# Four attentions with softmax on one core: the attention-value product of a four-head group in one step

## What was changed

A number of steps `avs` is given to each attention in place of the slots of a group, `gs` (4 for 512 keys, 2 for 256 keys), and it is 1. The product of a group is one step that runs over all key tiles, in the last slot of the next group. The matmuls, their operands, the waits ahead of the first of them and the signal behind the last are the same ones.

```diff
@@ class Att @@
         self.lead = 2 * self.gs + 1
+        self.avs = 1
@@ body @@
         if s >= a.gs:
-            out.append(("AV", n, (s // a.gs - 1, s % a.gs)))
+            out += [("AV", n, (s // a.gs - 1, x)) for x in range(a.avs) if (x + 1) * a.gs // a.avs - 1 == s % a.gs]
         elif n > lo:
             p = att(n - 1)
-            out += [("AV", n - 1, (NG - 1, x)) for x in range(p.gs) if x * a.gs // p.gs == s]
+            out += [("AV", n - 1, (NG - 1, x)) for x in range(p.avs) if (x + 1) * a.gs // p.avs - 1 == s]
@@ moe0_steps @@
-    out = [("loadres", B - 1, None)] + [("AV", B - 1, (NG - 1, p)) for p in range(att(B - 1).gs)]
+    out = [("loadres", B - 1, None)] + [("AV", B - 1, (NG - 1, p)) for p in range(att(B - 1).avs)]
@@ moe1_steps @@
-    out = [("loadres", n, None)] + [("AV", n, (NG - 1, p)) for p in range(att(n).gs)]
+    out = [("loadres", n, None)] + [("AV", n, (NG - 1, p)) for p in range(att(n).avs)]
@@
-GROUP = count(("AV", "f.down", "m1.y"), lambda st: st[0] != "AV" or st[2][1] == att(st[1]).gs - 1)
+GROUP = count(("AV", "f.down", "m1.y"), lambda st: st[0] != "AV" or st[2][1] == att(st[1]).avs - 1)
@@
 def group(n, g):
-    return GROUP[("AV", n, (g, att(n).gs - 1))]
+    return GROUP[("AV", n, (g, att(n).avs - 1))]
@@ tensor engine, step AV @@
-                    for t in range(t0 * a.kt // a.gs, (t0 + 1) * a.kt // a.gs):
+                    for t in range(t0 * a.kt // a.avs, (t0 + 1) * a.kt // a.avs):
                         for hh in range(GH):
...
-                    if t0 == a.gs - 1:
+                    if t0 == a.avs - 1:
                         last.then_inc(av_filled, 1)
```

## The computation

```
x += tanh(g)*att0(layernorm(x), ctx, ctx)     # 512 keys
x += tanh(g)*moe0(layernorm(x))               # 8 experts, top 1
z  = layernorm(x)
y  = ln(z + att1(z, z, z))                    # 256 keys
y  = ln(y + att2(y, ctx, ctx))                # 512 keys
x += tanh(g)*ln(y + relu(y@fc1+b1)@fc2+b2)
z  = layernorm(x)                             # att3, 256 keys, causal, rotary
u  = z + att3(rmsnorm(z));  x += tanh(g)*(u + moe1(rmsnorm(u)))

att(q,k,v): softmax(q k^T / sqrt(8)) v, for each of 16 heads
```

## Where the time went without the edit

| | |
|---|---|
| times of 2 runs | 1484.44 and 1513.96 us, median 1499.2 us |
| profiled execution | 1495.84 us, span 1494.1 us, mean granted clock 0.922 |
| PE busy | 1324.2 us (89%), 8424 instructions |
| PE weight load busy | 651.4 us (44%) |
| VectorE (DVE) busy | 889.0 us (60%) |
| ScalarE (ACT) busy | 694.6 us (46%) |
| GpSimd (POOL) busy | 305.0 us (20%) |
| AV matmuls (L1413) | 3072 instructions, 258.1 us busy, mean 407 ns |
| row maxima on DVE (L1086, L1090) | 768 of 0.69 us, 511.3 us busy |
| chain that ended last | PE 53%, issue 24%, POOLq 9%, DVE 6%, DMA 4%, ACT 2% |

### Profiler output for the unedited kernel

How to read it: one execution, slowest core, us unless ns; L and a number is a source line. 1 busy time by engine, 2 the same in 40 slices (tenths; PEclk the granted TensorE clock), 3 DMA queues, 4 the chain that set the end, 5 groups by cost and what they waited for, 6 DMA issues and landing times.

```text
span 1494.1 us, 25336 instructions
## 1 busy us (share of the span) xinstructions
PE 1324.2 (89%) x8424; PEld 651.4 (44%) x8424; DVE 889.0 (60%) x1922; ACT 694.6 (46%) x1064; POOL 305.0 (20%) x896
## 2 busy tenths in 40 slices
PE   3999999889999997989889998878888888879998
PEld 1344445434444443444334443434455556534333
DVE  2788788534444434666568867768475866533333
ACT  1466766623334333655546655545333333423333
POOL 3222331100001002323323223212132322100000
PEclk9999999979999996888879999999889989989999
DMA  6555544110102202454544543423233333120010
GB/s 184 163 147 152 154 142 139 48 28 0 36 8 67 67 22 76 142 152 147 168 129 142 156 141 95 147 83 112 70 108 108 119 97 117 62 54 24 18 29 14
DMA packets 163175, 144.40 MB, mean 97 GB/s; under 512 B 11739, under 2 KB 136931, under 8 KB 163043
## 3 DMA queue, kind: packets, MB, share of 16 engines
q1 hardware_dynamic: 163046, 142.79, 32.5%
HBM read 79.05 MB, written 62.91 MB: 95 GB/s over the span
## 4 chain that ended last, share of the span: by engine, by line
PE 53%; issue 24%; POOLq 9%; DVE 6%; DMA 4%; ACT 2%; DVEq 1%; SPq 1%; POOL 0%; PEldq 0%; ACTq 0%
PE e_ps L1494 8%; PE av_ps L1501 7%; PE e_ps L1395 6%; PE av_ps L1413 6%; PE s_ps L1361 4%; DMA Qst<-mrow 3%; PE av_ps L1575 3%; PE e_ps L1564 3%; PE s_ps L1367 3%; PE e_ps L1565 3%; PE misc L1347 3%; POOLq L863 2%; POOLq L836 2%; PE misc L1428 1%; DVE nmax L1090 1%
## 5 line engine op out<-in xcount | busy, mean ns | idle before, releaser
L922 ACT ACTIVATE prob<-e_ps 128x1024 f32<-128x1024 f32 (+1 forms) x384 | 378.9, 988 | 289.8 <-PE e_ps L1395 216.2
L1086 DVE TENSOR_REDUCE nmax<-s_ps 128x1 f32<-128x512 f32 x512 | 338.0, 687 | 102.2 <-PE s_ps L1361 101.2
L1395 PE MATMUL e_ps<-Qst,Kst 75*128 75x256 bf16 x1408 | 248.4, 291 | 25.4 <-DMA Qst<-mrow 18.5
L1413 PE MATMUL av_ps<-prob,Vx 128*32 128x256 f32 (+1 forms) x3072 | 258.1, 407 | 8.8 <-ACT FB L995 6.4
L1090 DVE TENSOR_REDUCE nmax<-s_ps 128x2 f32<-128x512 f32 x256 | 173.4, 688 | 132.1 <-PE s_ps L1367 70.4
L1361 PE MATMUL s_ps<-Kst,Qst 72*128 72x512 bf16 x512 | 208.8, 411 | 34.7 <-DVE nmax L1086 29.7
L1395 PEld LDWEIGHTS e_ps<-Qst,Kst 75*128 75x128 bf16 x1408 | 139.6, 103 | 92.2 <-DMA Qst<-mrow 25.5
L1205 DVE TENSOR_TENSOR prob<-prob,s_ps 128x512 f32<-128x512 f32 x128 | 87.8, 686 | 147.3 <-ACT prob L972 146.5
L972 ACT ACTIVATE prob<-e_ps,b 128x512 f32<-128x512 f32 x128 | 87.9, 687 | 147.1 <-PE e_ps L1494 146.4
L1367 PE MATMUL s_ps<-Kst,Qst 72*128 72x256 bf16 x512 | 129.8, 309 | 17.5 <-DVE nmax L1090 17.1
L1494 PE MATMUL e_ps<-FB,wbig 128*128 128x512 f32 x256 | 136.9, 626 | 0.0
(11 more groups left out here) (179 smaller groups left out, 1637.3 us busy)
## 6 DMA issues: line engine op xcount, KB each, us to landing
q_parts<-qp SPq DMA_DIRECT2D x96, 192.0 KB, 2.4
k_parts<-kp SPq DMA_DIRECT2D x48, 384.0 KB, 3.4
Qst<-q_parts SPq DMA_DIRECT2D x128, 144.0 KB
Kst<-k_parts SPq DMA_DIRECT2D x64, 288.0 KB
k_parts<-kp SPq DMA_DIRECT2D x48, 192.0 KB, 2.4
Kst<-k_parts SPq DMA_DIRECT2D x64, 144.0 KB
ctxT<-in_ctxT SPq DMA_DIRECT2D x16, 256.0 KB, 4.9
wbig<-in_w SPq DMA_DIRECT2D x16, 256.0 KB, 4.8
```

The costliest lines, as they stand in the source:

```text
L922: act.activation(dst, src, ACT.Exp).then_inc(e_drained, 1)
L1086: ve.tensor_reduce(nmax[:, g, u, h % GH:h % GH + 1], s_ps[:, u, :], AX.X, ALU.max, negate=True).then_inc(s_drained, 1)
L1395: last = pe.matmul(o, Ks[0:KROWS, par, h, t * P:t * P + P], Qst[0:KROWS, par, h, :], start=True, stop=not a.rope)
L1413: last = pe.matmul(av_ps[VW * hh:VW * hh + VW, SQ - w:SQ], Vx[:, par, t, h, :], prob[:, place, off * SQ:off * SQ + w], start=(t == 0), sto ...
```

## Timing with the edit

The kernel now needs 1.1% more time.

The changed kernel takes 1509.9 us, the median of 11 runs (1498.5 to 1518.4), against 1502.9 us for the kernel before (10 runs beside them, 1484.4 to 1534.1). The ratio is 1.011, 95% interval 1.007 to 1.016: slower by about one per cent (it is more than the 1.005 of the two medians because executions far above the fastest of their kernel are left out of it). The profiled execution took 1516.42 us, its span is 1514.6 us, 20.5 us longer than before. The medians lie only 7.0 us apart, so the traces show the loss larger than it is on average.

What follows compares the result with a forecast made beforehand. TensorE was taken to set the pace in the attentions, busy 138.75 of 150 us in attention 0. Savings of 42 + 13 = 55 us, half let through as 25 to 30 us, gave 1472 us, range 1438 to 1508 us.

Steps and rivals of the forecast that it cites:

- half of the saved TensorE time would come through: Whole kernel: of 55 us of TensorE time saved in the attentions, 25 to 30 us would shorten the kernel.
- the clock would stay up: All attentions: the terms summed to 1472 us include none for a fall of TensorE's granted clock.
- The burst: AV product of a 512-key group: 1.93 us in one run against 2.28 us in four pieces, about 0.35 us less.
- VectorE-bound: Plain slots without AV: about 1.0 us of TensorE work, under VectorE's 1.35 us of row maxima, so VectorE sets the pace.
- VectorE did idle for want of scores around the burst: During the 1.93 us burst: VectorE has one 0.69 us reduction, then idles some 1.2 us, with only two score banks.
- The end of a group's product kept its slot: Signal behind a group's last AV piece: stays in its slot, so nothing downstream moves.
- The saving per switch: S unit behind AV: 0.32 us against 0.22 us behind E, so each removed switch gives another 0.10 us.
- the 2.6 us that I had summed: 512-key attentions: each group loses three switches and about 0.35 + 0.30 = 0.65 us of TensorE time.
- the strongest way to the other side: Attentions: gaps lower TensorE's clock, to 0.79; with VectorE's idle time about 1535 us; slower by over 2% had chance 0.09.

## Afterwards

### Why the prediction was wrong

I forecast 1472 us, between 1438 and 1508 us; the kernel took 1509.9 us, slower than before by 1.1% (interval 0.7% to 1.6%). Two steps failed: that half of the saved TensorE time would come through, and that the clock would stay up.

**The main cause.** In the attentions with 512 keys the AV pieces (each one key tile's part of the attention-value product of four heads) had given TensorE work in every slot (1024 columns of scores), which covered its waits for the other engines. In one burst per group they leave three slots of four with less TensorE work than VectorE needs for its row maxima, while VectorE, which can run only two score banks behind, idles during the burst. TensorE now runs with gaps, and its granted clock drops to the lower of its two levels (1.2 in place of 2.4 GHz) more often. Attention 0 went from 222.0 us with no fall of the clock to 232.8 us with three, attention 2 from 315.9 us at clock 0.91 to 346.1 us at 0.85. With the change in these two attentions alone the kernel took 1535.6 us, 2.3% over the kernel before; with the change in the 256-key attentions alone 1493.5 us, 1.1% under it.

**How the loss divides.** In attention 0 it is clock. A batch takes 31.7 us at full clock and about 35 us when the clock falls; it fell in three, 10 us together. The first batch lost 2.4 us more, since TensorE, at half clock from the start, rose to full clock at 68.9 us in place of 60.7. The cheaper AV product gave back 0.4 us in each batch at full clock, and 10.8 us remain. In attention 2 both terms count. TensorE's idle time grew from 315.9 - 280.7 = 35.2 us to 346.1 - 293.6 = 52.5 us, 10.0 us of it in waits for row maxima (16.8 to 26.8 us). Its time at half clock grew from 2 x 0.09 x 315.9 = 57 us to 2 x 0.15 x 346.1 = 104 us; the fallen batch of attention 0 paid 3.2 us for 2 x 0.10 x 34.9 = 7 us at half clock, so that is an estimated 22 us more. Both together are more than the 30.2 us measured, as the shorter AV product gives some back.

**Steps that held.** The burst (the product of a four-head group in one step) is cheaper than its four pieces: 1.87 us for what took 4 x 0.57 = 2.28 us, 0.41 us where I had 0.35. AV's busy time fell from 258.1 to 219.2 us. Slots with neither AV nor a side step did turn VectorE-bound (1.19 us, where the same slot of the changed kernel took 0.91 us once VectorE's row maxima were halved). VectorE did idle for want of scores around the burst, though for 0.68 us in attention 0 and 1.63 us in attention 2 and not the 1.2 us that I had. The end of a group's product kept its slot.

**The saving per switch was mis-sized.** I took another 0.10 us per removed switch between AV and its neighbours, from an S unit (one of a slot's two score matmuls for the row maxima) that seemed to last 0.32 us behind an AV piece and 0.22 us behind E (the transposed scores). That was misread: the timeline shows the S behind AV followed by E after 0.23 us, as any S. It is the S ahead of an AV step, or ahead of a transpose of the row maxima, that takes 0.31 us, and slots with such a transpose keep that. The side steps also lost the cover of the AV piece. The transposes of the row maxima added 0.07 us beside an AV piece (0.64 in place of 0.57 us) and take 0.21 to 0.27 us alone, and one of them now waits 0.53 us for ScalarE. With VectorE's row maxima halved in both kernels, a full-clock batch of attention 0 took 30.7 us with the change and 31.1 us without: TensorE's busy time fell by 1.15 us and its idle time rose by 0.75. That is 0.4 us of gain in place of the 2.6 us that I had summed (4 groups x 0.65 us).

**"Half of the gain comes through" had no row behind it.** I said that projections and transposes fill many of the lighter slots, priced VectorE there by its two reductions alone and put TensorE's other waits at nothing. In attention 2 VectorE's side operations stand between the reductions in the same queue (residual, sums of the norm, scale and shift), and there TensorE waited 1.45 and 1.71 us in one batch, where it had waited 0.64 and 0.9 us with the AV piece in between. In attention 0 the listed waits for row maxima even fell (7.1 to 3.2 us), but waits for ScalarE ahead of the small transposes came in; over the whole kernel these grew from 2.0 to 13.8 us. Halving the row maxima left them at 13.8 us. So the average slot did not set the waits; the slots with side work did, on VectorE and on ScalarE.

**The clock was put in the tail, and it was the main term.** I named a fall of the clock as the strongest way to the other side, with 1535 us, and gave a kernel slower by over 2% a chance of 0.09; the sum of the forecast has no term for it. Gaps are what lowers it. When VectorE's row maxima were halved in the changed kernel, the falls in attention 0 vanished with every burst in place (211.9 us). When extra matmuls filled some of the light slots, again with every burst in place, the clock rose from 0.96 to 0.99 in attention 0 and from 0.85 to 0.90 in attention 2, and the first three batches of attention 2 kept full clock: 31.7, 32.5 and 32.6 us, where the changed kernel took 35.8, 36.8 and 36.9. The 416 additional matmuls came at no net time (1512.3 us). The Trainium skill, page "TensorE: Matmul & The Clock Gate", section "HAM oscillation — how this bites in real kernels", tells of a kernel whose waits between short runs of matmuls throttle the engine again and again; the traces agree in that waits bring the falls (three in attention 0), with VectorE and ScalarE in place of the DMA as what is waited for.

**The gain in the 256-key attentions is clock as well.** With the change there alone, attention 1 took 175.4 us at clock 0.89 in place of 190.6 us at 0.80. Half-clock time fell from 2 x 0.20 x 190.6 = 76 us to 2 x 0.11 x 175.4 = 39 us, which at the same rate (3.2 us for 7 us at half clock) is an estimated 17 us, enough for all of the 15.2 us. Why the falls become fewer there has not been isolated.

**What stays open.** Which single gap brings a fall is not settled. In the changed kernel a wait of 0.94 us for ScalarE stands just ahead of all three falls in attention 0, yet the same wait stands in the third and fourth batch, at full clock throughout, and in five batches of the kernel before, without a fall. How much of the loss in attention 2 is due to VectorE's side operations was not isolated: halving the row maxima in both kernels left 18.9 us of its 30.2. Two steps of two key tiles helped the kernel as a whole (1478.4 us, 1.7% under the kernel before) and attention 2 (302.4 us), yet four batches of attention 0 had a fall and took 34.3 us or more; why this is the best of the schedules tried is open.

### What to carry to other kernels

Before a filler is gathered into one place, ask for each stretch that it leaves which engine sets the pace there without it, side operations of that engine's queue included, and which waits the filler had covered; an engine that is 75% busy on average can bind three slots of four. A saving of switches on TensorE is worth what a batch at full clock shows (here 0.4 us of 32 us), and one fall of its clock in a batch cost eight times that (3.2 us). Try such a change by stage: the same edit gained 1.1% in the attentions with 256 keys and lost 2.3% in those with 512.

### What the runs showed of the hardware

- The scatter of this kernel goes with TensorE's granted clock. Two executions of the kernel before took 1490.7 us (span 1488.9 us, clock 0.923) and 1512.8 us (span 1511.0 us, clock 0.907). In half-clock time that is 229 against 281 us, and half of the difference, an estimated 26 us, is near the 22 us measured.
- No single gap has to be long for the clock to fall. In attention 0 of the changed kernel the longest listed wait of TensorE is 0.94 us and its idle time 2.6 us in a batch of 34.9 us, and the clock fell for 6.8 us.
- TensorE starts this kernel at half clock, and its schedule moves the first rise: 60.7 us in the kernel before, 68.9 us with one burst per group, 60.5 us with one burst per group and extra matmuls in the light slots, 58.4 us with one burst per group and VectorE's row maxima halved.
- TensorE's busy time did not follow the result: 1324.2 us before, 1318.9 us after, for a kernel that is slower. The Trainium skill, page "Trainium Kernel Development and Optimization", section "Performance Expectations", calls matmul busy time a bad metric for the distance to the roofline, since matmuls are pipelined; here it hid a lower AV cost and a lower clock at once.
- An AV run of 32 instructions on 32-column groups takes 1.93 us at full clock and 3.64 us at half clock, close to twice; the four matmuls of an E step take 0.60 and 1.06 us.
